# Attention's order: half of Q and K made inside the pairs, V ahead of the scores, lagged chunk stages, and two buffers moved

## The diff under test

- Q and K of the second half of the tokens are made inside attention: one group after the stages of pairs 0, 1, 3, 5, 7 and 11, in bank 7. The scores of a pair wait only for the parts that they read.
- V comes ahead of the first scores. DVE copies V before it takes the first two maxima.
- The stages of a chunk come at fixed lags behind its pairs (VALUES 1, SUMS 2, SPREAD 3, PROJECT 4), now ahead of the pair's transposes, and the loop runs past the last pair, with the next layer norm's steps between the last stages.
- TensorE's two fillers in each pair (eight in the first) become two in the first three pairs and one later, and none in pairs with other work. ACT makes a chunk's copy and the high part ahead of the second exp, and DVE's order in a pair is changed.
- In the second mixture two groups of shared matmuls stand ahead of the second half's logits.
- The loads of the output weights and of the next experts wait until `y_rows` is back. `e1` and `p2_t[0]` move out of `scratch`, where `xn_high` and `xn_low` live, into the room of the first three experts' weights, and these three load after the last chunk's values.
- DVE's value load for the bias of a layer 0 block comes ahead of its wait for the block.

```diff
@@ -322,10 +322,15 @@
         q_high = [act_h, hid_t]
-        e1 = [scratch_at(1024 * i, 4, TOKENS_IMG) for i in range(3)]
-        p2_t = [scratch_at(3072, 4, TOKENS_IMG),
+        def early_at(o):
+            return w_first[:, o:o + 4 * TOKENS_IMG].rearrange("p (a b) -> p a b", a=4)
+        e1 = [early_at(4 * TOKENS_IMG * i) for i in range(3)]
+        LATE = -(-4 * 4 * TOKENS_IMG // per_expert)
+        p2_t = [early_at(3 * 4 * TOKENS_IMG),
                 xn_t_room[:, 0, :].rearrange("p (a b) -> p a b", a=4),
                 g_room[:].rearrange("p a (b c) -> p (a b) c", b=2)]
@@ -385,14 +390,32 @@
         N_CHUNKS = N_HEADS // HPC
         PAIRS_CHUNK = HPC // 2
+        VALUES, SUMS, SPREAD, PROJECT = 1, 2, 3, 4
         def chunk_at(p, lag):
             c = (p - lag + 1) // PAIRS_CHUNK - 1
-            if c == N_CHUNKS - 1 or (p - lag + 1) % PAIRS_CHUNK or c < 0 or c >= N_CHUNKS:
-                return None
-            return c
+            return None if (p - lag + 1) % PAIRS_CHUNK or c < 0 or c >= N_CHUNKS else c
+        def image_at(p):
+            c = chunk_at(p, PROJECT)
+            return c // HC if c is not None and c % HC == HC - 1 else None
+        STEPS = range(N_PAIRS + PROJECT)
+        QK_ORDER = [(c, 0) for c in range(QKC)] + [(c + HC * k, 1) for c in range(HC) for k in range(2)]
+        QK_STEPS = (0, 1, 3, 5, 7, 11)
+        def qk_bank(i):
+            return i if i < QKC else 7
+        def qk_at(p):
+            return QKC + QK_STEPS.index(p) if p in QK_STEPS else None
@@ -462,15 +485,21 @@
             bring_back(sp, L0, 0)
-            sp.wait_ge(L0.y_ps, NB0)
+            for s in L0.y_in[0:2]:
+                sp.wait_ge(s, 16 * TOPK)
             sp.dma_start(wo, d["wo"]).then_inc(s_attw, 16)
-            for e in range(EARLY):
+            for e in range(LATE, EARLY):
                 sp.dma_start(wg_up[:, e], d["gate_up"][:, e]).then_inc(s_w1a, 16)
             sp.wait_ge(x_biased, 1)
             sp.dma_start(w_second[:], d["down"]).then_inc(s_w1b, 16)
             sp.wait_ge(sc_ps, N_PAIRS)
             for e in range(EARLY, MIDDLE):
+                sp.dma_start(wg_up[:, e], d["gate_up"][:, e]).then_inc(s_w1a, 16)
+            sp.wait_ge(av_ps, N_CHUNKS)
+            for e in range(LATE):
                 sp.dma_start(wg_up[:, e], d["gate_up"][:, e]).then_inc(s_w1a, 16)
@@ -633,19 +662,24 @@
+            def high_part(i):
+                c, half = QK_ORDER[i]
+                act.wait_ge(qk_ps, i + 1)
                 if c < HC:
-                    if n >= 2:
-                        act.wait_ge(parts_ready, n - 1)
-                    ins = nc.scalar.copy(q_high[n % 2][:].bitcast(F32R), bank[:, n % 6, :])
+                    b = i % 2 if i < QKC else 1
+                    if i >= 2:
+                        act.wait_ge(parts_ready, i - 1 if i < QKC else i)
+                    ins = nc.scalar.copy(q_high[b][:].bitcast(F32R), bank[:, qk_bank(i), :])
                 else:
-                    ins = nc.scalar.mul(k_high[:, c - HC, half * HALF:(half + 1) * HALF], bank[:, n % 6, :],
+                    ins = nc.scalar.mul(k_high[:, c - HC, half * HALF:(half + 1) * HALF], bank[:, qk_bank(i), :],
                                         D ** -0.5)
                 ins.then_inc(high_ready, 1)
+            for i in range(QKC):
+                if i == SECOND_HALF:
+                    act_norm_transposes(act, 1, (2, 3))
+                high_part(i)
@@ -675,13 +709,15 @@
             act.wait_ge(v_ps, NT // 2)
             exp_scores(0)
             exp_scores(1)
-            for p in range(N_PAIRS):
+            for p in STEPS:
                 if p + 2 < N_PAIRS:
                     exp_scores(p + 2)
-                exp_att(p)
-                if chunk_at(p, 1) is not None:
-                    out_copy(chunk_at(p, 1))
-            out_copy(N_CHUNKS - 1)
+                if chunk_at(p, VALUES) is not None:
+                    out_copy(chunk_at(p, VALUES))
+                if qk_at(p) is not None:
+                    high_part(qk_at(p))
+                if p < N_PAIRS:
+                    exp_att(p)
@@ -864,13 +900,14 @@
             def result(L, b, u, turn):
+                if L.l == 0:
+                    at = dve.value_load(blk_weights[0:1, 2, bass.ds(b, 1)], min_val=0, max_val=(E0 - 1) * C)
                 dve.wait_ge(L.y_ps, b + 1)
...
                 else:
-                    at = dve.value_load(blk_weights[0:1, 2, bass.ds(b, 1)], min_val=0, max_val=(E0 - 1) * C)
                     ins = v.tensor_tensor(y[u][:], bank[:, 1, 0:C], fc2_b[:, bass.ds(at, C)], ALU.add)
@@ -958,19 +995,24 @@
             dve.wait_ge(L0.sum_ready, NT)
             ln_stats(1)
             ln_rows(1, 1)
+            def low_part(i):
+                c, half = QK_ORDER[i]
...
                 ins.then_inc(parts_ready, 1)
+            for i in range(QKC):
+                if i == SECOND_HALF:
+                    xn_low_parts((2, 3))
+                low_part(i)
@@ -978,14 +1020,14 @@
-            neg_maximum(0)
-            neg_maximum(1)
             dve.wait_ge(filled, 1)
             for n in range(NT // 2):
                 dve.wait_ge(v_ps, n + 1)
                 v.tensor_copy(v_tok[:, 2 * n:2 * n + 2, :, 0:D].rearrange("p j h d -> p (j h) d"),
                               bank[:, 6 + n % 2, 0:2 * C].rearrange("p (m d) -> p m d", d=D)
                               ).then_inc(v_out, 1)
+            neg_maximum(0)
+            neg_maximum(1)
@@ -1020,24 +1062,24 @@
                                    bank[:, 7, 0:2 * C].rearrange("p (j c) -> p j c", c=C), ALU.add))
                 dve.sem_inc(x_new, 1)
-            for p in range(N_PAIRS):
-                if p == 0:
-                    neg_maximum(2)
-                if (chunk_at(p, 5) or 0) % HC == HC - 1:
-                    residual(chunk_at(p, 5) // HC)
-                attention(p)
+            neg_maximum(2)
+            for p in STEPS:
+                if p < N_PAIRS:
+                    attention(p)
+                if p == N_PAIRS:
+                    ln_stats(0)
+                if p == N_PAIRS + 2:
+                    ln_rows(2, 0)
+                if qk_at(p) is not None:
+                    low_part(qk_at(p))
+                if chunk_at(p, SUMS) is not None:
+                    invert_sums(chunk_at(p, SUMS))
+                if chunk_at(p, SPREAD) is not None:
+                    out_norm(chunk_at(p, SPREAD))
                 if p + 3 < N_PAIRS:
                     neg_maximum(p + 3)
-                if chunk_at(p, 2) is not None:
-                    invert_sums(chunk_at(p, 2))
-                if chunk_at(p, 3) is not None:
-                    out_norm(chunk_at(p, 3))
-            ln_stats(0)
-            out_norm(N_CHUNKS - 2)
-            invert_sums(N_CHUNKS - 1)
-            ln_rows(2, 0)
-            out_norm(N_CHUNKS - 1)
-            residual(IMAGES - 1)
+                if image_at(p) is not None:
+                    residual(image_at(p))
             ln_stats(1)
             ln_rows(2, 1)
             for s in plan[1][1]:
@@ -1296,27 +1338,36 @@
+            def queries_keys(i):
+                c, half = QK_ORDER[i]
+                if i >= QKC:
+                    pe.wait_ge(parts_ready, i)
+                    done = sum(2 * c + 1 + SPREAD <= QK_STEPS[i - QKC] for c in range(N_CHUNKS))
+                    if done:
+                        pe.wait_ge(o_ready, done)
                 for k in range(NCH):
...
                 ins.then_inc(qk_ps, 1)
+            for i in range(QKC):
+                if i == SECOND_HALF:
+                    norm_transposes(1, 1)
+                    pe.wait_ge(L0.sum_ready, NT)
+                queries_keys(i)
                 pair, img = (2 * p, 2 * p + 1), 2 * p // HEADS
                 if p >= 2:
                     pe.wait_ge(e1_ready, p - 1)
+                chunk = 2 * p % HEADS // HPC
+                pe.wait_ge(parts_ready, HC + 1 + chunk if 2 * img < IMAGES else QKC + 2 * (chunk + 1))
...
-            pe.wait_ge(parts_ready, 2 * QKC)
-            scores(0)
-            scores(1)
+            pe.wait_ge(xn_low_ready, 4)
             for n in range(NT // 2):
                 if n >= 2:
...
                 ins.then_inc(v_ps, 1)
+            pe.wait_ge(parts_ready, QKC)
+            scores(0)
+            scores(1)
             pe.wait_ge(v_out, NT // 2)
             def att_transpose(p):
-                if p:
-                    pe.wait_ge(p2_ready, p)
-                for _ in range(2 if p else 8):
-                    pe.matmul(bank[:, 4, 0:TOKENS_IMG], ident, mask, start=True, stop=True)
                 pe.wait_ge(att_ready, p + 1)
                 for m in range(2):
                     for kt in range(2):
+                done = sum(p < 2 * c + 1 + SPREAD for p in QK_STEPS)
+                pe.wait_ge(parts_ready, QKC + done)
...
@@ -1408,41 +1455,56 @@
+            def chunk_stages(p):
+                if p:
```

(61 more changed lines are left out.)

## The program it belongs to

```python
x = x + _L0_conv_ref(_gn(x), ...)            # 8 experts, top 2, and a shared one
t = _to_tokens(x)
t = t + _L1_attn_ref(_ln_t(t), w_qkv, w_out, b_out)
t = t + _L1_ffn_ref(_ln_t(t), ...)           # 16 experts, top 2, and a shared one

def _L1_attn_ref(x, w_qkv, w_out, b_out):
    qkv = jnp.einsum('bnc,fc->bnf', x, w_qkv).reshape(B, N, 3, H, D)
    qkv = jnp.transpose(qkv, (2, 0, 3, 1, 4))
    q, k, v = (qkv[0], qkv[1], qkv[2])
    att = jax.nn.softmax(jnp.einsum('bhxd,bhyd->bhxy', q, k) * SCALE, axis=-1)
    mask = _spa_mask(N, att.dtype)           # 0.5 where row % 64 == column % 64, else 1
    att = jax.nn.softmax(att * mask, axis=-1)
    out = jnp.einsum('bhxy,bhyd->bhxd', att, v)
    out = jnp.transpose(out, (0, 2, 1, 3)).reshape(B, N, C)
    return jnp.einsum('bnc,oc->bno', out, w_out) + b_out
```

## Baseline

| what | before |
|---|---|
| median of three runs | 509.32 us |
| the profiled execution | 508.83 us |
| its span | 507.0 us |
| TensorE (PE) busy | 455.0 us, 90% |
| VectorE (DVE) busy | 225.8 us, 45% |
| ScalarE (ACT) busy | 158.4 us, 31% |
| mean granted TensorE clock | 0.97 |
| PE on the chain that ended last | 76% |
| DVE, DMA, issue on it | 8%, 7%, 4% |

### One profiled run, no edit

One profiled execution on the slowest core, in us unless ns is written; L12 is line 12 of the kernel. 1 busy time (PEld: TensorE's weight loads), 2 busy tenths in 40 slices (PEclk: granted clock), 3 DMA queues, 4 the chain that ended last, 5 costly groups with the idle time before them and its releaser, 6 DMA issues.

```text
span 507.0 us, 7727 instructions
## 1 busy us (share of the span) xinstructions
PE 455.0 (90%) x2395; PEld 327.7 (65%) x2396; DVE 225.8 (45%) x597; ACT 158.4 (31%) x394; POOL 125.4 (25%) x136
## 2 busy tenths in 40 slices
PE   0999889999998598799999997799899999999996
PEld 0755456666668587777676766555577777777775
DVE  4465142222221475367878794545253333333322
ACT  2024312121221033348768683312222222222210
POOL 3201144454442000000000000000335455544430
PEclk9999989999999899579999999899999999999999
DMA  8997001111001980000000038093001101110006
GB/s 235 250 340 204 16 25 40 40 34 37 28 16 55 307 346 2 0 1 0 1 3 1 1 77 204 1 258 84 18 25 30 31 26 31 33 37 20 0 2 186
DMA packets 18057, 38.64 MB, mean 76 GB/s; under 512 B 4420, under 2 KB 13892, under 8 KB 17586
## 3 DMA queue, kind: packets, MB, share of 16 engines
q1 hardware_dynamic: 10610, 30.45, 21.0%
q0 software_dynamic: 5280, 6.32, 4.4%
q10 hardware_dynamic: 2144, 1.57, 1.0%
HBM read 35.16 MB, written 7.67 MB: 84 GB/s over the span
## 4 chain that ended last, share of the span: by engine, by line
PE 76%; DVE 8%; DMA 7%; issue 4%; ACT 2%; DVEq 1%; POOL 1%; POOLq 0%; ACTq 0%; SPq 0%
PE bank L1174 16%; PE bank L1189 12%; PE bank L1110 10%; PE bank L1168 5%; PE bank L1359 5%; DVE scratch L995 4%; PE bank L1354 4%; PE bank L1181 3%; PE bank L1312 3%; DMA w_first<-y_rows 3%; PE bank L1150 2%; DMA rows<-xn_rows,slot_tok 2%; PE bank L1096 2%; PE bank L1373 2%; PE bank L1341 2%
## 5 line engine op out<-in xcount | busy, mean ns | idle before, releaser
L1174 PE MATMUL bank<-w_first,rows_t 96*128 x248 | 85.4, 487 | 0.8 <-ACT rows_t L587 0.6
L502 POOL DMA_INDIRECT y_rows<-y,slot_row x54 | 55.4, 1025 | 108.2 <-DVE y L871 58.4
L494 POOL DMA_INDIRECT rows<-xn_rows,slot_tok x56 | 57.4, 1025 | 94.1 <-DVE slot_tok L821 36.9
L1189 PE MATMUL bank<-w_second,hid_t 128*128 x370 | 70.8, 331 | 7.6 <-issue 3.9
L1189 PEld LDWEIGHTS bank<-w_second,hid_t 128*128 128x128 f32 x370 | 59.1, 191 | 10.6 <-issue 10.5
L1174 PEld LDWEIGHTS bank<-w_first,rows_t 96*128 96x128 f32 x248 | 44.6, 190 | 26.2 <-issue 1.5
L655 ACT ACTIVATE scratch<-bank,neg_max 128x256 f32<-128x256 f32 x96 | 44.2, 481 | 8.4 <-PE bank L1341 7.5
L863 DVE TENSOR_TENSOR act_h<-bank,act_g 128x384 f32<-128x384 f32 x31 | 17.3, 557 | 63.8 <-PE bank L1174 63.8
L1168 PE MATMUL bank<-w_first,rows_t 96*128 (+1 forms) x92 | 44.3, 603 | 1.1 <-issue 1.0
L540 POOL COPY act_h<-o_inv 128x256 f32<-128x256 f32 x12 | 4.8, 403 | 154.6 <-DVE o_inv L1005 154.6
L995 DVE SCALAR_TENSOR_TENSOR scratch<-scratch,exp_inv,const 128x256 f32<-128x256 f32 x96 | 41.4, 492 | 0.8
(11 more groups left out here) (175 smaller groups left out, 658.5 us busy)
## 6 DMA issues: line engine op xcount, KB each, us to landing
w_first<-in_gate_up SPq DMA_DIRECT2D x16, 576.0 KB, 11.0
w_second<-in_down SPq DMA_DIRECT2D x1, 4608.0 KB, 25.9
w_first<-in_fc SPq DMA_DIRECT2D x1, 3072.0 KB
w_second<-in_fc SPq DMA_DIRECT2D x1, 3072.0 KB, 28.5
xn_rows<-xn_tok SPq DMA_DIRECT2D x2, 768.0 KB, 10.0
rows<-xn_rows,slot_tok POOLq DMA_INDIRECT x56, 2.6
y_rows<-y,slot_row POOLq DMA_INDIRECT x54, 2.3
w_first<-in_x_t SPq DMA_DIRECT2D x2, 384.0 KB, 5.0
```

The source lines that it names most:

```text
L494: pool.indirect_dma_start(rows[b % 2][:], None, xn_rows[L.l], bass.IndirectOffsetOnAxis(slot_tok[:, b:b + 1].bitcast(U32), 0), bounds_chec ...
L502: pool.indirect_dma_start(y_rows[L.l], bass.IndirectOffsetOnAxis(slot_row[:, b:b + 1].bitcast(U32), 0), y[b % 2][:], None, bounds_check=TO ...
L1174: ins = pe.matmul(bank[:, 5 + g, 0:I1], rows_t[0:CH, k, :], w(CH, (k * 2 + g) * I1, I1), start=(k == 0), stop=(k == NCH - 1))
L1189: ins = pe.matmul(bank[:, 1, 0:C], hid_t[:, tile(ic)], w(P, ic * C, C), start=(ic == 0), stop=(ic == L.IC - 1))
```

## A guess before measuring

It took the kernel from layer 0's last block to the second layer as one chain through TensorE, DVE and ACT. Terms 0.6 + 6.5 + 8.2 + 9 + 4 - 6 + 2.5 save 24.8 us: 484 us, 474 to 493.

## Measured

The edit saved 4.4% of the run time.

| what | before | after |
|---|---|---|
| median of the executions | 509.27 us (4) | 485.59 us (4, 484.60 to 489.71) |
| ratio, with its 95% interval | | 0.956 (0.949 to 0.964) |
| the profiled execution | 508.83 us | 484.60 us |
| its span | 507.0 us | 482.8 us |
| PE / DVE / ACT busy | 455.0 / 225.8 / 158.4 us | 431.6 / 222.7 / 157.3 us |

What follows compares the result with a forecast made beforehand.

Steps and rivals of the forecast that it cites:

- The value load: End of layer 0: the bias load behind the last block alone leaves the chain, minus 0.6 us, an estimate.
- The return of the rows: Behind layer 0: y_rows returns without weight loads beside it, 5 to 6 us instead of 11.99, minus 6.5 us.
- QK out of the serial stretch: Ahead of attention: half of all 72 Q and K matmuls leave the serial stretch, minus 8.2 us.
- V at full clock, and the way to the first transposes: From QK's last matmul to the first transposes: V in 5 us, fewer fillers, 15 us instead of 23.8, minus 9.
- The last twelve pairs: Second half of attention: without fillers DVE and ACT set about 3.4 us per pair instead of 3.8, minus 4 us.
- The first twelve pairs: First half of attention: six QK groups come in, about 9 us for two pairs instead of 7.5, plus 6 us.
- The tail behind the last transposes: End of attention: the tail, now one wait after the other, gives back perhaps 2.5 us.
- The way it might have been slower: In attention each pair waits in turn, TensorE at half clock: 24 pairs at 5.4 us, 522 us; slower 0.03.

## Review

### Why the time fell by 24 us, and where the prediction was right and wrong

**Main causes.** The kernel fell from 509.27 to 485.59 us chiefly through things beside attention's pairs. The largest single one is DVE's value load for the bias, moved ahead of its wait in layer 0's blocks: with it put back alone the kernel took 496.61 us, and layer 0's rows started to return at 160.48 us instead of 151.46, so 9.0 us are its own (7.2 to 8.8 by the profiles of five other kernels with the load ahead). Next are the loads of the next weights, held until the rows are back: with only these issued beside the return again, the kernel took 496.55 us and the way from the return's start to the first QK matmul 24.3 us instead of 14.3; against the kernel before, where it was 20.1, it fell by 5.8 us. Then 8.2 us of QK matmuls that left the serial stretch (and cost more in the pairs, below), and 7.3 us between QK and the first transposes, of which V's place is 3.6. Against these stand 2.9 us more in the 24 pairs and 4.8 us in the routing of the second mixture.

**The sum.** 24.8 us less was predicted, 23.7 measured, and that is close partly by luck. The stretch up to the return fell by 10.1 us where 0.6 was forecast. Of the 9.5 us not seen, 8.4 are the value load's; the other 1.1 are not tied to the change, and the kernel before had a lower clock between 70 and 80 us (0.83), the changed kernel and the one with the load put back 1.00. Against them stood losses of 2.7, 4.8 and 2.1 us that were not seen either, and smaller terms.

**The value load: 0.6 us predicted, 9.0 measured.** The step that failed: only the last block's load was counted as being on the path. It sits on DVE between TensorE's result and the scatter in all 23 blocks; 0.76 us pass from TensorE's end to the addition with it and 0.13 without. GpSimd issues the next gather behind that scatter, and TensorE waits for the gathered rows. The kernel's own chain in the middle of the blocks showed this, with the load, the result, the scatter of 1.02 us and the gather of 2.70 us in a row; it was read for the last block alone. Two blocks took 8.7 us there with the load behind the wait and 7.9 with it ahead.

**The return of the rows: 6.5 us predicted, 5.8 measured.** The loads beside it were the right cause, and the size was near, but the two terms of the difference were not the same transfers. The 11.99 us read before the change end with the second half of the tokens, the half for which 5 to 6 us were estimated is the first, and that had landed after 4.4 us before the change too, when the layer norm of the first half ran beside the wait. What the loads held up was the second half: its slowest transfer took 12.0 us beside them and 6.6 alone. Now the chain goes through the first half (4.76 us) and its norm, so the stretch gains 5.8 us.

**QK out of the serial stretch: 8.2 us predicted and measured.** 17.25 us became 9.08.

**V at full clock, and the way to the first transposes: 9 us predicted, 7.3 measured.** V went from 10.10 to 5.33 us, as forecast. The step mis-sized is what stays: TensorE is idle behind V until the first exps are there, and the granted clock falls to 0.50 (1.2 GHz) from 186 us on, so the first group of QK inside attention takes 2.86 us and the first transposes 1.71, instead of 1.50 and 1.09 at 1.00. The loss of clock was moved, not removed. With the first scores and maxima put back ahead of V alone, V took 10.05 us and the stretch 20.1 instead of 16.5, so V's place is worth 3.6 us. The rest is the eight fillers, 6.49 us ahead of the first transposes before, and the group of 2.86 us that stands there now.

**The last twelve pairs: 4 us predicted, 5.8 measured.** From pair 12's transposes to the last, 45.9 us became 40.1; a pair took 4.17 us before and 3.64 after. The step mis-sized is the time before: 3.4 us a pair was forecast against 3.8, the average of all 24, while these later ones took 4.17. The pair fell a little less far than forecast, but the pairs with a projection gained also, from 6.0 or 6.2 us to 4.8. What the fillers left out, the lagged stages and DVE's order each gave here was not run apart.

**The first twelve pairs: 6 us more predicted, 8.7 measured.** Right in mechanism: DVE makes the low part of Q or K before it takes the next maximum, and both stand before the next pair's product, so group, high part, low part, maximum, product and transposes ran in a row (1.51, 0.60, 0.75, 1.09 and 1.68 us). The size was missed by 2.7 us. Two of the five groups behind the first transposes ran at the lower clock, 2.90 and 2.64 us instead of 1.50, which is 2.5 us on the chain. With only the maximum moved ahead of the low part, the twelve pairs took 48.3 us instead of 54.4 and the kernel 481.10. With all groups ahead of V they took 42.2 us. The groups so cost 12.3 us in the pairs, fillers and clock included, and save 7.7 up to the first transposes: the part that gives the change its name is a loss of about 4.6 us as ordered. With the maximum first it is a gain of about 1, worked out from two runs and not run against each other: the transposes of pair 12 start 88.5 us after the return's start, and 89.8 us with all groups ahead of V. In the medians the loss is not visible, 484.88 us with all groups ahead of V against 485.59; the traces show it.

**The tail behind the last transposes: 2.5 us predicted, 0.4 measured.** The lagged stages, the table load (1.28 us) and the norm's steps still follow one another there, 22.1 us before and 21.7 after. Also, a shared group of 1.72 us now stands ahead of the second half's logits, and so on this stretch of the chain; with it put back the stretch took 21.0 us, so 0.7 us are its own.

**The routing of the second mixture: nothing predicted, 4.8 us lost.** That same group had filled TensorE's wait while DVE picks the top two. Without it TensorE is busy for 1.37 of the 4 us behind the logits, the granted clock falls to 0.50, and the shared matmuls behind run at it. With this group alone put back behind the logits, the stretch to the first expert matmul took 25.2 us instead of 30.0 and the kernel 481.43.

**The way it might have been slower** did not come: TensorE did not stay at half clock through attention. It fell to it in single pairs (0.60 between 222 and 226 us in the changed kernel's profile).

### What to carry to other kernels

A register load that an instruction needs belongs ahead of that instruction's wait, above all in a loop in which another engine's queue passes the result on: 0.76 us on one engine came back as about 0.8 us in every two blocks. When work is laid into a pipeline's pairs, put its last step behind those with which its engine feeds the next pair, and compare what it costs there with what it saves in front. Before moving work out of TensorE's wait, ask what the clock does in the wait without it: a group of 1.7 us moved cost 5.5. And before the waits for a transfer are compared between two kernels, look which part of it the next engine was waiting for.

### What the runs showed of the hardware

The executions of one kernel differed by up to 2%, and the mean granted clock went with the time: the kernel with the value load put back took 493.11 us at 0.976 and 500.37 at 0.952, the one with all of QK ahead of V 477.15 at 0.986 and 486.95 at 0.965. 0.01 of mean clock is so about 3 to 5 us. Which gaps lose the clock is not the same in all kernels and places: 1.4 us behind QK lost it, 1 us gaps between the changed kernel's pairs lost it at 222 us and not before. From 230 us to the last transposes TensorE is busy for 8.3 to 9.7 us in each window of 10 us before the change and for 8.1 to 8.7 after it, so there is more idle time in which this can happen, and a difference of less than 5 us between two of these kernels has to be read in the stretch that was edited, not in the medians. The profile with the loads beside the return is of an execution with a lower clock (0.952, 500.69 us); of it only the transfer, and the stretch behind that, is used.
